# Softmax denominators in graph attention: GpSimd's pairwise sums replaced by TensorE counts of every key tile

**Profiler page.** How to read it: one execution, slowest core, us unless ns; L and a number is a source line. 1 busy time by engine, 2 the same in 40 slices (tenths; PEclk the granted TensorE clock), 3 DMA queues, 4 the chain that set the end, 5 groups by cost and what they waited for, 6 DMA issues and landing times. The chain is left out here.

```text
span 3220.3 us, 41843 instructions
## 1 busy us (share of the span) xinstructions
PE 2998.1 (93%) x13536; PEld 1826.0 (57%) x13536; DVE 2646.0 (82%) x3764; ACT 1740.7 (54%) x1877; POOL 1488.8 (46%) x823
## 2 busy tenths in 40 slices
PE   7999999999999999899997899998989998999997
PEld 6788887878777767678774433333333333333332
DVE  6888887888888867888888989897979797988931
ACT  5666666666666566566653044544444444444454
POOL 4555554455543434355432044454445444444454
PEclk9999999999999999999998599999999999999998
DMA  9999998999988867699971233332323232242211
GB/s 362 354 345 350 340 335 316 339 353 332 341 312 314 288 243 285 213 345 354 331 278 49 95 111 99 100 108 86 111 82 109 86 108 93 79 131 83 82 56 43
DMA packets 134504, 679.71 MB, mean 211 GB/s; under 512 B 13088, under 2 KB 18592, under 8 KB 68768
## 3 DMA queue, kind: packets, MB, share of 16 engines
q1 hardware_dynamic: 132640, 675.33, 58.9%
q10 hardware_dynamic: 1664, 1.72, 0.2%
HBM read 674.90 MB, written 2.10 MB: 210 GB/s over the span
## 5 line engine op out<-in xcount | busy, mean ns | idle before, releaser
L550 DVE TENSOR_TENSOR adj_lo<-raw,adj_hi 128x2048 fp32r<-128x2048 f32 x512 | 1197.9, 2360 | 248.0 <-ACT adj_hi L370 239.4
L370 ACT ACTIVATE adj_hi<-raw 128x2048 fp32r<-128x2048 f32 x512 | 977.8, 1916 | 486.5 <-DMA raw<-adj_t_dram 318.8
L880 POOL TENSOR_TENSOR E<-E 128x1024 f32<-128x1024 f32 x256 | 632.0, 2489 | 802.0 <-PE psum L1054 802.0
L949 ACT ACTIVATE E<-psum 128x512 f32<-128x512 f32 x1024 | 579.9, 596 | 665.0 <-PE psum L1045 651.0
L1170 DVE CUSTOM_DVE_ANT_0 masked<-psum,mask_q 128x512 bf16<-128x512 f32 x1024 | 648.9, 685 | 48.6 <-PE psum L1010 43.5
L450 PE MATMUL psum<-adj_hi,x_hi 128*128 128x512 f32 x2048 | 587.0, 409 | 41.3 <-POOL x_lo L333 20.6
L1045 PE MATMUL psum<-QB,K 98*128 98x512 f32 x1024 | 572.8, 593 | 0.0
L457 PE MATMUL psum<-adj_lo,x_hi 128*128 128x512 f32 x2048 | 555.5, 393 | 15.5 <-DVE adj_lo L550 15.0
L453 PE MATMUL psum<-adj_hi,x_lo 128*128 128x512 f32 x2048 | 558.4, 395 | 4.2 <-issue 4.2
L1010 PE MATMUL psum<-K,QA 96*128 96x512 f32 x1024 | 442.6, 484 | 46.4 <-DVE maxima L1170 34.6
L450 PEld LDWEIGHTS psum<-adj_hi,x_hi 128*128 128x128 f32 x2048 | 385.4, 191 | 151.5 <-issue 39.1
(11 more groups left out here) (141 smaller groups left out, 2019.6 us busy)
## 6 DMA issues: line engine op xcount, KB each, us to landing
raw<-adj_t_dram SPq DMA_DIRECT2D x448, 1024.0 KB, 7.0
raw<-adj_dram SPq DMA_DIRECT2D x64, 1024.0 KB, 7.1
raw_q<-adj_dram SPq DMA_DIRECT2D x128, 512.0 KB, 3.6
raw_t<-adj_t_dram SPq DMA_DIRECT2D x128, 512.0 KB, 4.2
out_dram<-y SPq DMA_DIRECT2D x8, 256.0 KB, 2.5
w_sb<-weights_dram ACTq DMA_DIRECT2D x1, 960.0 KB, 8.9
X<-x_dram SPq DMA_DIRECT2D x1, 256.0 KB, 3.2
rows<-bias_rows_dram ACTq DMA_DIRECT2D x3, 64.0 KB, 11.3
```

What stands on the lines that cost most here:

```text
L370: act.activation(adj_hi[:, slot, :], raw[:, slot, :], ACT.Copy, **sums)\
L550: nc.vector.tensor_tensor(adj_lo[:, slot, :], raw[:, slot, :], adj_hi[:, slot, :].bitcast(F32), ALU.subtract)\
L880: pool.tensor_tensor(E[:, q % 2, part_], E[:, q % 2, part_], E[:, 2, part_], ALU.add)\
L949: act.activation(E[:, exp_slot(t), h * CHUNK:(h + 1) * CHUNK], bank(h % 2), ACT.Exp)\
```

**Old kernel.**

- time, median of 3 runs: 3224.15 us (3218.46 to 3226.76)
- span of the profiled execution: 3220.3 us
- TensorE (PE) busy: 2998.1 us, 93%
- VectorE (DVE) busy: 2646.0 us, 82%
- ScalarE (ACT) busy: 1740.7 us, 54%
- GpSimd (POOL) busy: 1488.8 us, 46%
- `pool.tensor_tensor` of E, line 880: 256 times, 632.0 us, 2489 ns each
- `sum_values`, line 1054: 2048 records, 284.6 us

**Computes.**

```python
attn = jnp.einsum('nhc,mhc->hnm', q, k) / np.float32(np.sqrt(C))
mask = adj == 0.0
neg = jnp.where(mask[None], -jnp.inf, attn)
m = jnp.max(neg, axis=-1, keepdims=True)
e = jnp.where(mask[None], 0.0, jnp.exp(neg - m))
denom = jnp.sum(e, axis=-1, keepdims=True)
alpha = e / jnp.where(denom == 0.0, 1.0, denom)
out = jnp.einsum('hnm,mhc->hnc', alpha, v)
```

**Modification.** The two GpSimd additions for each pair of tiles are gone, with their semaphore. TensorE counts each tile's exponentials right from E, 32 times a chunk instead of 16, one tile behind the scores. E has two buffers instead of three, used in turn, and ScalarE waits for the count of two tiles before.

```diff
-        E = sb("E", [P, 3, HEADS * CHUNK])
+        E = sb("E", [P, 2, HEADS * CHUNK])
...
         def exp_slot(t):
-            return (t // 2) % 2 if t % 2 == 0 else 2
+            return t % 2
...
-                        for hp in range(2):
-                            part_ = slice(2 * hp * CHUNK, 2 * (hp + 1) * CHUNK)
-                            pool.wait_ge(exp_done, HEADS * (NT * c + 2 * q + 1) + 2 * hp + 2)
-                            pool.wait_ge(summed, NT * c + 2 * q + 1)
-                            pool.tensor_tensor(E[:, q % 2, part_], E[:, q % 2, part_], E[:, 2, part_], ALU.add)\
-                                .then_inc(pair_added, 1)
...
-                            if t % 2 == 0 and h == 0:
-                                at_least(act, counted, PAIRS * c + q - 1)
-                            if t % 2 == 1 and h == 0:
-                                at_least(act, summed, NT * c + t - 1)
-                            if t % 2 == 1 and h % 2 == 0:
-                                at_least(act, pair_added, 2 * (PAIRS * c + q - 1) + h // 2 + 1)
+                            if h == 0:
+                                at_least(act, counted, NT * c + t - 1)
...
-                def count_pair(c, q):
-                    pe.wait_ge(pair_added, 2 * (PAIRS * c + q + 1))
-                    if q == 0:
+                def count_tile(c, t):
+                    if t == 0:
                         at_least(pe, denoms_read, c)
                     for h in range(HEADS):
                         mm = nc.tensor.matmul(bank(DEN_BANK)[h * C:(h + 1) * C, :], ones[:, :],
-                                              E[:, q % 2, h * CHUNK:(h + 1) * CHUNK],
-                                              start=(q == 0), stop=(q == PAIRS - 1))
+                                              E[:, exp_slot(t), h * CHUNK:(h + 1) * CHUNK],
+                                              start=(t == 0), stop=(t == NT - 1))
...
                         sum_values(c, t - 1)
                         j = sides(items[3:5], c, base, j)
-                        if t % 2 == 1 and t > 1:
-                            count_pair(c, (t - 3) // 2)
-                        elif t == 1 and with_finish:
-                            count_pair(c - 1, PAIRS - 1)
+                        count_tile(c, t - 1)
                         j = sides(items[5:], c, base, j)
```

More of the change, by code:

```diff
@@ L711, in graph_kernel @@
         summed = sem("summed")
-        pair_added = sem("pair_added")
         counted = sem("counted")
@@ L914, in copy_denominators @@
                 def copy_denominators(c):
-                    act.wait_ge(counted, PAIRS * (c + 1))
+                    act.wait_ge(counted, NT * (c + 1))
                     act.activation(denom[:, :], bank(DEN_BANK), ACT.Copy).then_inc(denoms_read, 1)
@@ L940, in body @@
                             act.wait_ge(scores_done, HEADS * (NT * c + t) + h + 1)
-                            q = t // 2
-                            if t % 2 == 0 and h == 0:
-                                at_least(act, counted, PAIRS * c + q - 1)
-                            if t % 2 == 1 and h == 0:
-                                at_least(act, summed, NT * c + t - 1)
-                            if t % 2 == 1 and h % 2 == 0:
-                                at_least(act, pair_added, 2 * (PAIRS * c + q - 1) + h // 2 + 1)
+                            if h == 0:
+                                at_least(act, counted, NT * c + t - 1)
                             act.activation(E[:, exp_slot(t), h * CHUNK:(h + 1) * CHUNK], bank(h % 2), ACT.Exp)\
@@ L1079, in body @@
                                 sum_values(c - 1, NT - 1)
+                                count_tile(c - 1, NT - 1)
                             for h in range(HEADS):
@@ L1108, in _ @@
                 sum_values(NC - 1, NT - 1)
-                count_pair(NC - 1, PAIRS - 1)
+                count_tile(NC - 1, NT - 1)
                 base = side_base(NC - 1) + FINISH
```

**Outcome.** The edit hardly moved the run time (+0.21%).

The kernel after takes 3227.57 us (median of 20 runs, 3220.08 to 3232.43), the one before 3218.47 us (20 runs, 3211.46 to 3226.76). The ratio is 1.0021, 95% interval 1.0014 to 1.0029: 0.2% slower. The profiled executions span 3226.6 and 3220.3 us.

What follows compares the result with a forecast made beforehand. TensorE and VectorE were taken as close to balance, busy 166.4 and 157.2 of 180 us. 3224 us plus 73 for seven chunks and 14 for the last gave some 3311, lowered for hidden stalls to 3300 us, range 3260 to 3335.

Steps and rivals of the forecast that it cites:

- The price of the counts: On TensorE: 1.06 us for each count of 8 records; sixteen more are 17 us a chunk, 136 us over eight chunks.
- The mechanism on VectorE: Without GpSimd's additions both masks fall from 1.44 and 1.24 to 0.69 us, saving VectorE 162 us, some 23 a chunk.
- I take 6 to 7 us a chunk as given back: In each of seven chunks, TensorE regains 6 to 7 of its 13 us idle time, so a chunk grows by 10.5 us.
- the turn of the row maxima: Within TensorE's 13 us idle time a chunk: a part counted as not VectorE's slowness; no size of its own.
- Stalls that the busy time hides: Small stalls between TensorE's overlapping matmuls, shortened by a faster VectorE; they lower the forecast from some 3311 to 3300 us.
- The rival side: VectorE alone paces the seven chunks; its 162 us leave the path, 136 us come on; near 3198 us; faster 0.09.
- The last chunk: The chunk without side scores: VectorE is idle anyway, 16 more counts cost about 14 us, nothing comes back.

**Why the prediction was wrong.**

**The main cause of the outcome: two effects of the same size cancel in every steady chunk of the attention.** Each chunk of 512 queries took 173.4 us before and takes 173.1 us after. With GpSimd's additions left out and the counts kept at 16, a chunk took 157.5 us: the additions cost 15.9 us, because they held VectorE's operations up and TensorE waited for these. Going from there to 32 counts (the products of TensorE with a block of ones that give the denominators) costs 15.6 us. The sum over seven chunks is -2.2 us, and what remains is the last chunk, where TensorE's counts are paid for and the release brings little: +10.0 us. With 1.5 us less ahead of the chunks, the spans differ by 6.3 us (3220.3 and 3226.6).

**The price of the counts was right.** 1.06 us a block, 17 us a chunk, was forecast. It is 15.6 us, 0.97 us a block, where TensorE is full. Next to GpSimd's additions 16 more counts cost only 4.9 us (173.4 to 178.3 us, the additions being idle ones in the second kernel). TensorE's waits for VectorE were shorter there; the prediction didn't use that case, and it isn't the one that the change ends in.

**The mechanism on VectorE was right.** The forecast was that both masks would fall to 0.69 us and give VectorE some 23 us a chunk. They fell to that (694 and 689 ns on average, from 1441 and 1236), and with other operations that the prediction left out VectorE's busy time fell by 27 us a chunk. The hold is by the instruction: in the kernel before, a mask begun at 2406.20 us ended at 2408.91 us, 0.55 us after GpSimd's second addition did; with each addition cut in eighths, GpSimd's work on a pair rose to 8.54 us, but the masks fell to 0.88 and 0.86 us and the whole kernel from 3220.12 to 3172.64 us. With the additions moved to a scratch buffer that no other engine touches, the masks stayed long (1.81 and 1.17 us), so it isn't the exponentials' data that is contended. The Trainium skill, page "SBUF — State Buffer", section "SBUF: two separate sides", says that GpSimd and VectorE's two-port operations take one shared pair of ports as an exclusive lock for a whole instruction; the traces agree for these masks, with the numbers above.

**The step that failed: "I take 6 to 7 us a chunk as given back".** The measured return is 15.9 us with the counts unchanged, over twice that. The prediction looked at TensorE's idle time, 13 us a chunk, and took half of it for waits on other things than VectorE's slowness. Two things were wrong in that, and a third was about right:
- Three quarters of the idle time was VectorE's doing. With the additions left out and 16 counts kept, TensorE's idle share fell from 7.2% to 1.9%, from 12.6 to 3.0 us a chunk, so 9.6 us went, not 6.5. The prediction set the turn of the row maxima aside as no part of VectorE's slowness; it is. From 1900 to 3100 us TensorE waited 35.6 us for row maxima and 25.3 us for the rows that VectorE makes of the finished maxima, up to 3.8 us at a time, and both are gone without the additions. Behind GpSimd's additions two of the operations for these rows, of 128x4, took 2.12 and 2.28 us; after the change they take 0.17 us.
- The clock wasn't priced. The granted clock averaged 0.97 from 1960 to 3040 us and 0.996 from 1960 to 2860 us with the additions left out; as an estimate, 3% of 173.4 us against 0.4% of 157.5 us are 4 to 5 us a chunk. It fell behind stalls: a block of value sums that took 1.06 us took 1.94 us right after TensorE had idled 0.69 and 0.25 us for the row maxima, and again 1.94 us after an idle time of 3.70 us. The Trainium skill, page "TensorE: Matmul & The Clock Gate", section "A second HAM failure mode: psum-queue depth-cycling", describes another kernel, in which short idles between groups of matmuls keep the clock falling and rising; this trace agrees in part, since other gaps (3.21 of 5 us busy) brought no fall.
- Stalls that the busy time hides are the rest of the 15.9 us, by the same estimate some 2 us a chunk. A matmul counts as busy until it ends and the next usually starts long before: behind one long mask, 0.70 us of matmuls took 1.22 us from start to start, and only 0.25 us of the difference was on record as idle. The prediction gave such stalls 11 us in all, 1.6 us a chunk. No run separates stalls from clock, so this division stays an estimate.

**The rival side was nearer than its chance.** The prediction's strongest way to a faster kernel said that VectorE sets the pace of the seven chunks and all its excess leaves the path. The runs lie nearer to that than to the forecast: 15.9 us a chunk came back, of the 23 us that the rival had for the masks. The chance of "no change" was 0.05, although two terms of 136 and 162 us with opposite signs stood in the same sum; the 0.86 for slower rested on one factor, the share given back, that no row had measured.

**The last chunk.** Forecast +14 us for its counts and nothing back. The counts cost 14.4 us (147.2 to 161.6 us without additions), but 4.4 us came back (151.6 to 147.2 us with the additions left out). At the very end TensorE's final count had waited for GpSimd's last additions. The chain of waits of the kernel before, in order of time (start us, us, what):

```profile
3190.27 1.04 PE psum L1054 x8
...
3191.45 4.65 POOL E L880 x2
3196.10 19.25 issue
```

Here 4.65 us of GpSimd stand in the chain right behind the last value sums. The prediction overlooked them. That they are the whole of the 4.4 us fits in size but wasn't tested by itself.

**What to carry to other kernels.**

When a helper engine is relieved and the work moved to the engine that is busiest, price both sides as a change of pace: what the held operations cost the busiest engine before, and what the new work costs it once they no longer hold it up. Ask of each of its idle times which operation ended it, and whether that operation is itself held; tiny ones count too: the rows made by operations of 128x4 stood behind 25.3 of the 60.9 us of waits that went. In this kernel the idle share alone was too low a measure: 9.6 us a chunk of idle time went, but 15.9 us came back, since a lower clock and hidden stalls went with it. And before GpSimd's work is given up, try it in smaller instructions: with the same additions in pieces of 128x128 the kernel took 3172.64 us against 3220.12 and left TensorE its 16 counts, 1.5% faster where the change itself was 0.2% slower.

**What the runs showed of the hardware.**

- A GpSimd addition of 128x1024 (2.46 us) held a VectorE operation that takes 0.69 us alone for up to 2.9 us in all. VectorE's `masked` operation, which reads a bank of PSUM and a mask, took 685 ns with the additions and 688 ns without: it isn't held. Others on SBUF are: the copy of `xr` (128x512, SBUF to SBUF) took 2.48 us at the median before and 0.43 us after, and the operations of 128x4 on `row_max` and `minus_hi` took up to 2.14 and 2.27 us before and 0.17 us after.
- Eight GpSimd additions of 128x128 take 0.50 us each, 4.0 us in place of 2.46 us for one of 128x1024 (the idle additions; 2.49 us in the kernel before). GpSimd becomes 1.6 times as slow, and the kernel faster all the same (3172.64 against 3220.12 us).
- Idle gaps of TensorE of 0.69 and 0.25 us, 1.04 us in a window of 5 us, stood at the start of a fall of the granted clock to a mean of 0.87 and 0.79 in two such windows. A gap of 3.70 us stood ahead of a window at 0.50. In another window 1.79 us of idle time brought no fall (clock 1.00).
